# A third PSUM bank for decoded chunks, contiguous index rows, two products in other forms, and a new order

## The chip, the cores and the metric

The kernel runs on all 8 NeuronCores of one Trainium2 chip, two cores to each of the four sequences. Every core does the attention and the quantized linear stage for all 512 tokens of its sequence up to the point where only its own 256 rows are needed, and the last block (the "ghost" feed-forward) for its own rows alone. The cores don't talk to each other. The metric is the device time in microseconds of the slowest core.

## The reference, cut to what matters

```python
x = x + attn(layernorm(x))       # 16 heads of 32, 8 KV heads; per token, random sin/cos features, no softmax
x = x + xattn(layernorm(x), side, ctx)   # two int8-style linears: smooth factors, row scales, round, product, silu(gate)*up
x = x + ffn(layernorm(x))        # w = lut[idx]; silu(x @ Wg.T) * (x @ Wu.T) @ Wd.T, inner width 1376
# x: (4, 512, 512) f32; side: (4, 512, 512); ctx: (4, 512, 256)
# lut: 16 floats; gate_idx, up_idx: (1376, 512) int32; down_idx: (512, 1376) int32
```

The three weight matrices of the feed-forward are given as int32 indices into a table of 16 values and have to be decoded on the chip.

## The kernel before, in words

**The decoding.** The indices are cut into 33 chunks of up to 128 x 512: gate and up in turn (22), then down (11). Two chunks make a pair. A pair goes through five hands: SyncE loads the int32 indices (`load_idx`, letter A), ScalarE turns them to bytes (`compact`, B) and spills them to memory (C on ScalarE), SyncE reads them back replicated into four partition quarters (`replicate`, C on SyncE), and VectorE makes four feature tiles of them by one xor each (`features`, D, L742; a ring of 7 tiles). TensorE decodes a chunk in four steps (`decode`, x, L986), each of 8 products of 128 rows x 32 columns, four of which lie side by side in the array and write the four partition quarters of a PSUM bank. ScalarE copies the bank to f16 (`high`, E), TensorE subtracts that copy in PSUM by one 128 x 128 product with minus identity (`remainder`, F, L1015), and ScalarE copies what is left as the low half (`low`, G). From chunk 22 (`DIRECT_FROM`) VectorE subtracts instead and F issues nothing. `cb` has two banks, so the decode of chunk k waits for the low half of chunk k-2.

**The rest.** Letters t and I: transposes of normalized x and the products for q, k and v, four token tiles of 4 steps. Q to Y: per tile the rotation, the features, scores (U, 64 products of 32 x 32), mask, mix (W, 64 more) and the split of the result in two f16 halves (X, Y). Z: output product, four tiles in the four banks of `fb`. 0 to 4: residual, statistics and the second normalization. 5 to 9 and !: the column peaks and smooth factors. @, #: scaling of weights (VectorE and GpSimd) and x. $ to &: row scales. (, _: rounding by adding MAGIC on ScalarE in f32. ), `: f32 transposes on TensorE (L1117); *, {: copies to bf16 with MAGIC subtracted. +: the integer products; , to /: results and statistics. =: transposes of the third normalization. ~, d, e: gate, up and down products of the 11 inner tiles, with hidden rows made by ScalarE (silu), VectorE and GpSimd between them. f: the last residual (L961) and the stores.

**What sets the order.** Each engine runs a list written out by hand as a string of such letters (`MERGE`, L66 to L87); every letter takes the next step of its kind. Semaphores alone tie the lists together. A wait therefore holds everything behind it on its engine. On SyncE that goes for DMA issues: `replicate` waits for a spill, `load_idx` for a compaction three pairs back, and `context` (p, L470) for the last attention output, because its target lies in the attention's buffers.

Of the kernel before, what the change touches and what calls it, by code (L numbers as in the profile page):

```python
# [39 lines left out]
QMAX = 127.0  # L40
EPS_Q = 1e-6
# [13 lines left out]
DIRECT_FROM = 22  # L55
R = 32
QUARTERS = P // R
GROUPS = LUT // QUARTERS
# [9 lines left out]
        "acbagbgbbhhcaaAAAicilAcAAjmCljACAjjCAlhAnAAlnAAmmCkknmnACACAokkCAAoAAACCoApAoAAACACAACApACCCACCff"  # L68
    ),
    "Pool": (  # L70
        "qqqNqMONMONOMNOM22228@@@@8@@@@::ddddddddddd"
    ),
# [58 lines left out]
def numbers(first, second=None):  # L131
# [5 lines left out]

STEPS = {
# [4 lines left out]
    "e": ("down", numbers(OC)), "f": ("y", numbers(OWN_TILES)), "g": ("bias_load", numbers(2)), "h": ("const_load", numbers(3)),  # L143
# [36 lines left out]
def decoder_kernel(nc, xperm, xnat, side, sideT, ctx_w, ctxT, wqkv, bqkv, wo, bo, rmat, lut, gidx, uidx, didx,  # L180
                   cosN, sinN, mask, ident, quarter, solve, flip, out):
    with ExitStack() as ctx:
# [144 lines left out]
        wT_in, id_in = sem("wT_in"), sem("id_in")  # L327
# [31 lines left out]
        y_ready, y_done, out_done = sem("y_ready"), sem("y_done"), sem("out_done")  # L359
# [12 lines left out]

        def ffn_bank(n):
            return fb[:, n % 4, :]
# [14 lines left out]
        def _(sp):  # L389

            def load_idx(k):
# [4 lines left out]
                dst = idx_raw[:, j % RAW, columns * i:columns * i + columns]  # L396
                if k < GU_CHUNKS:
# [30 lines left out]
            def step(kind, b, m):  # L428
# [46 lines left out]
                elif kind == "y":  # L475
                    sp.wait_ge(y_done, m + 1)
                    sp.dma_start(out[m * P:(m + 1) * P, :], xa[:, m, :]).then_inc(out_done, 16)
# [777 lines left out]
```

## Time and profile before

| what | value |
|---|---|
| time, median of 3 runs | 217.37 us (217.34 to 217.87) |
| profiled execution: time / span of its slowest core | 216.87 us / 215.1 us |
| spans of the 8 cores | 209.4 to 215.1 us |
| TensorE busy | 181.1 us, 84% |
| VectorE busy | 147.8 us, 69% |
| ScalarE / GpSimd busy | 104.3 / 63.7 us |
| moved by DMA | 29.98 MB, 139 GB/s on average |

The busy share is an average over four parts: the start (to about 19 us), the attention (to 84 us), the quantized stage (to 154 us) and the feed-forward. Windows of the trace show each by itself. All numbers are of core 4, the slowest of the profiled execution, in us from the start of its span.

### The profile page before, as it was taken

The page shows a single profiled execution, that of the slowest core. Times are in us where ns is not written, and L with a number is a line of the kernel's source. Part 1 is how long each engine was busy: PE and PEld are TensorE (multiplying, and loading weights), DVE is VectorE, ACT ScalarE, POOL GpSimd, SP SyncE. Part 2 cuts the span into 40 slices and gives each one's busy share as a digit, 9 for nine tenths or more (in the row PEclk, how much of TensorE's full clock was granted, in tenths as well). Part 3 has the DMA queues.
Part 4 walks back from the last instruction along what each step waited for, and adds up shares of the span by engine and source line. Part 5 has one row for each costly group of instructions (what it writes and reads, how often), then busy time and mean ns, then how long its engine had stood idle before and what let it go on. Part 6 is the DMA issues. An engine that isn't in the chain of part 4 may idle for free.

```text
span 215.1 us, 5319 instructions; the slowest of 8 cores (209.4 to 215.1 us)
## 1 busy us (share of the span) xinstructions
PE 181.1 (84%) x2212; PEld 99.1 (46%) x2214; DVE 147.8 (69%) x280; ACT 104.3 (48%) x176; POOL 63.7 (30%) x55
## 2 busy tenths in 40 slices
PE   0249679999495888989885999989999999999993
PEld 0114244445263454434333634343488746659641
DVE  1079758979967688789896999999708640630442
ACT  2184656538346464157548886585662230121320
POOL 5020699998770000131352002400203110121010
PEclk9999999999979999999999999999999999999999
DMA  5994288798859846951996527200035300010002
GB/s 122 260 334 109 33 222 201 186 274 206 185 109 307 221 147 197 223 150 52 244 321 263 195 101 222 99 3 0 27 123 174 98 3 0 5 61 0 3 0 98
DMA packets 28834, 29.98 MB, mean 139 GB/s; under 512 B 7623, under 2 KB 21576, under 8 KB 28810
## 3 DMA queue, kind: packets, MB, share of 16 engines
q1 hardware_dynamic: 26362, 27.52, 45.7%
q10 hardware_dynamic: 2448, 2.13, 3.0%
q8 instruction: 17, 0.28, 0.5%
q14 instruction: 7, 0.06, 0.1%
HBM read 26.46 MB, written 3.18 MB: 138 GB/s over the span
## 4 chain that ended last, share of the span: by engine, by line
PE 49%; DVE 18%; DMA 14%; ACT 7%; issue 6%; SPq 2%; POOL 2%; DVEq 0%; ACTq 0%; POOLq 0%
PE fb L977 20%; PE cb L986 12%; PE qb L977 6%; DMA home<-side 5%; DMA region<-wqkv 5%; DVE features L742 3%; DMA idx_rep<-idx_scr 3%; PE qb L1080 2%; DMA idx_scr<-idx_code 2%; PE qb L1117 2%; PE qb L1069 2%; DVE home L930 2%; ACT wqkv_h L603 1%; DVE home L856 1%; DVE small L903 1%
## 5 line engine op out<-in xcount | busy, mean ns | idle before, releaser
L986 PE MATMUL cb<-features,table 128*32 128x512 fp8e5 (+1 forms) x1056 | 62.6, 377 | 4.8 <-ACT gate_l L594 4.0
L742 DVE TENSOR_SCALAR features<-idx_rep,flip_sb 128x2048 uint16<-128x2048 uint16 (+2 forms) x68 | 49.8, 764 | 2.0 <-DMA idx_rep<-idx_scr 2.0
L986 PEld LDWEIGHTS cb<-features,table 128*32 128x32 f16 x1056 | 25.1, 96 | 35.2 <-issue 11.8
L977 PE MATMUL fb<-wqkv_h,xnT 128*128 128x512 f16 x64 | 21.8, 407 | 9.5 <-DVE xnT L774 5.7
L544 POOL TENSOR_TENSOR home<-sil,home 128x256 f16<-128x256 f32 (+1 forms) x11 | 7.4, 668 | 47.2 <-ACT home L563 47.2
L957 DVE TENSOR_TENSOR sil<-sil,fb 128x256 f32<-128x256 f32 (+1 forms) x11 | 4.6, 417 | 22.4 <-PE fb L977 16.9
L517 POOL TENSOR_TENSOR rn<-rn,mhalf 128x24 f32<-128x24 f32 x4 | 19.1, 4778 | 0.0
L489 POOL TENSOR_TENSOR rstdq<-rstdq,mhalf 128x1 f32<-128x1 f32 x6 | 5.0, 846 | 43.0 <-DVE rstdq L705 43.0
L576 ACT ACTIVATE idx_code<-idx_raw 128x1024 uint8<-128x1024 int32 (+2 forms) x17 | 17.2, 1013 | 0.8 <-DMA idx_raw<-didx 0.8
L977 PEld LDWEIGHTS fb<-wqkv_h,xnT 128*128 128x128 f16 x64 | 6.6, 103 | 19.3 <-DVE xnT L774 6.1
L977 PE MATMUL qb<-down,home 128*128 128x512 f16 (+1 forms) x66 | 15.2, 379 | 0.0
L977 PE MATMUL fb<-xnT,gate_h 128*128 128x256 f16 (+1 forms) x88 | 14.9, 273 | 0.0
L977 PE MATMUL fb<-xnT,up_h 128*128 128x256 f16 (+1 forms) x88 | 14.7, 273 | 0.0
L690 ACT ACTIVATE sil<-fb 128x256 f32<-128x256 f32 (+1 forms) x11 | 4.2, 381 | 19.2 <-PE fb L977 19.2
L824 DVE TENSOR_TENSOR down<-cb,down 128x512 f16<-128x512 f32 (+1 forms) x11 | 7.5, 685 | 8.1 <-ACT down L594 8.1
L977 PE MATMUL fb<-wqkv_l,xnT 128*128 128x512 f16 x32 | 12.9, 404 | 0.0
L977 PE MATMUL fb<-xnT,up_l 128*128 128x256 f16 (+1 forms) x44 | 12.0, 273 | 0.0
L977 PE MATMUL fb<-xnT,gate_l 128*128 128x256 f16 (+1 forms) x44 | 12.0, 273 | 0.0
L526 POOL TENSOR_TENSOR region<-region,sin_sb 128x384 f32<-128x384 f32 x8 | 10.0, 1275 | 2.6 <-ACT region L623 2.4
L531 POOL TENSOR_TENSOR small<-small,phalf 128x4 f32<-128x4 f32 x2 | 3.5, 1730 | 24.1 <-DVE small L873 24.1
L594 ACT ACTIVATE down<-cb 128x512 f16<-128x512 f32 (+1 forms) x11 | 6.6, 596 | 8.3 <-PE cb L986 8.2
L977 PE MATMUL fb<-wo_h,region 128*128 128x512 f16 x32 | 10.2, 379 | 0.0
(145 smaller groups left out, 329.4 us busy)
## 6 DMA issues: line engine op xcount, KB each, us to landing
idx_rep<-idx_scr SPq DMA_DIRECT2D x15, 512.0 KB, 5.1
idx_raw<-didx SPq DMA_DIRECT2D x11, 256.0 KB, 7.8
idx_raw<-gidx SPq DMA_DIRECT2D x10, 256.0 KB, 5.3
idx_raw<-uidx SPq DMA_DIRECT2D x10, 256.0 KB, 6.3
region<-wqkv SPq DMA_DIRECT2D x4, 512.0 KB, 10.3
idx_scr<-idx_code ACTq DMA_DIRECT2D x15, 128.0 KB, 3.6
xa<-xperm SPq DMA_DIRECT2D x4, 256.0 KB, 9.3
home<-wo SPq DMA_DIRECT2D x4, 256.0 KB, 6.9
```

The lines of the kernel that those rows point to most:

```text
L489: nc.gpsimd.tensor_tensor(rstd2[a][:, t:t + 1], rstd2[a][:, t:t + 1], mhalf[:, 0:1], ALU.pow).then_inc(rstd_ready[a], 1)
L517: nc.gpsimd.tensor_tensor(rn[:, m % 2], rn[:, m % 2], mhalf[:], ALU.pow).then_inc(rn_ready, 1)
L526: last = nc.gpsimd.tensor_tensor(half(qsin, a), half(q, 1 - a), half_row(sin_sb, m, a), ALU.mult)
L544: nc.gpsimd.tensor_tensor(hT[0:M, 1, m, :], sil[0:M, m % 2, :], hT[0:M, 0, m, :], ALU.subtract).then_inc(h_lo, 1)
L576: nc.scalar.activation(idx_code[:, b % CODES, 0:columns], idx_raw[:, b % RAW, 0:columns], ACT.Copy, scale=float(1 << CODE_SHIFT)).then_inc ...
L594: nc.scalar.activation(dst, src, ACT.Copy).then_inc((weight_hi, weight_lo[0])[part], 1)
L742: V.tensor_scalar(features[:, g % RING, 0:words], idx_rep[:, b % REPS, 0:words], flip_sb[:, m:m + 1], None, ALU.bitwise_xor).then_inc(feat ...
L824: V.tensor_tensor(dst, src, weight_target(b, 0)[0], ALU.subtract).then_inc(weight_lo[1], 1)
L930: V.scalar_tensor_tensor(out=quant[b].mixed[:, t % 2, :], in0=fb[:, t, :], scalar=small[:, 16 + t:17 + t], in1=quant[b].wrow, op0=ALU.mult ...
L957: V.tensor_tensor(sil[0:M, m % 2, :], sil[0:M, m % 2, :], ffn_bank(2 * m + 1)[0:M, 0:OWN], ALU.mult).then_inc(h_ready, 1)
L977: last = T.matmul(dst, a, b, start=start and n == 1, stop=stop and n == total)
L986: last = T.matmul(cb[R * q:R * q + R, k % 2, 0:columns], table[:, part, m, :], slot[:, pair * q + columns * i:pair * q + columns * i + col ...
```

## The change

- `THIRD_FROM = 16`: from chunk 16 on, decoded chunks go in turn to three banks, the third being the fourth bank of `fb`. Chunk k then waits for the low half of k-3. `FB_BANKS = 3`: all other users of `fb` share three banks, with waits that are new: the fourth output product for x1 of tile 0, the fourth x transpose for the first copy, the fourth integer product for the first result; in the feed-forward, gate m waits for the hidden row m-2 and up m for the silu of m-1.
- The indices are one array in which each chunk's columns are contiguous per partition: a gate or up chunk is 128 rows of 2 KB where it was 512 rows of 512 B.
- The subtraction (F) is four products of 128 rows x 32 columns, of the same form as the decoding.
- Rounding adds MAGIC + 0x6500, so that the low half word of the f32 is an f16 number; transposes ) and ` are f16 products of that half (every second element) with minus identity, and the copies multiply by -1 and subtract 1280.
- Down products are two letters, one for each output tile; the last residual and the store are in three parts (tile 0; two halves of tile 1).
- A semaphore for each of the two transposed side inputs.
- New order strings for all five queues.

```diff
 "SP": (
-  "acbagbgbbhhcaaAAAicilAcAAjmCljACAjjCAlhAnAAlnAAmmCkknmnACACAokkCAAoAAACCoApAoAAACACAACApACCCACCff"
+  "aabgcgbbbchahAaAciAliAcAjACAhjlAAjCAAmCAACAAmlkjCmnnlkAmnCnpkAAAAAkCooAAACAoCoAApACCCCACACAAACCfff"
 "Activation": (
-  "svuvwvsvuLKJsBCsuLJKBCuBCzJRKELTEBGzCJzLKGRTEXBGRETzCEBGXRGETCXBGCEXBE44BG4CGCE4GEBGCEBCGE?GEEBG__(_G_*C({{{{("
-  "*|*E-(-*G-BE-CGEGEBG?EGE(G__E_(_{{{{**|GEGEE<<>>EC~BE~CBddC~d~~dBEEd~Ed~~EdCd~d~~EdEdE"
+  "vswusvvuvKLJBCssuJLKBCBJzuCKRzELBECGTKJBRGzXCETBEGRGBTLCEXzRGTXEGECXEBCB4BG44GEG4ECGCEEGGBB?EGEC(G*_(_C*E_(_(*"
+  "{{{{*|BEC---G-EGBECGGE?EGGE(_E_*G__E{{{({|*GEBC<E><>E~B~dBdECE~d~Cd~~Edd~Ed~EE~dEd~d~d"
 "DVE": (
-  "qrvuqvrwvvqruNqMHyruMPNDDDDuMNDSPDzDDDMDNSVPDDVYSPDzVYDSzzDDYV}YDDDD012D0312D30512D0351253DD5D7D8DD9DD#@#[$][$"
-  "]^%[%^]&#[^&#]$^D{%{DD&D$D%,&,-}-5,D5-,5-D5D78DDD9D##$@@@@@%$[[]%&]D[[]^^]D^D{{{&^{DDDD,,..//::GGGGGGGGGGGGGGG"
-  "GGGGGGGGD;D;G>>ddDDdDDDGDDGdGdDGdDDDGdGDddddDDGDDGGff"
+  "qqrvrwuvvvuqMqrrHuyNMPDNDDDMuNPSDzDDDVDNMSPDDVDYzSPVDDYSzDDYVDzDDYDD}01}2D012301D3203155253DD5D7D8DDD9D##@$[%["
+  "$&]%#^#[&]D^]$$[%%^&]&D^{{DDDDD,,D--,,-555-5D7D8DDDD9D##@@@@$@%[&[[][$]^]]^DD^%^{{{{&DDGGGGGGGGGGGGGGGGGGGGGGG"
+  "D,D./,:./;:GD;DDDG>>dDDdDGdDGddDGDDdDGGDdDDDddGGdGdfff"
 "PE": (
-  "tIItIIIIItItIIIIQxxxxxxxxIFIIIQFUxxxxxxxUWFQxxxxxWUFQFxxxxxxWUxxFWxxxxZZZZFFxxxxxxFxxxx6FxxxxFxx!xFxxxxxxFxxxx"
-  "F``)xx``)|+)++x)xF+xxxFxxxxF6xxxxxFx!xxFxxxxFxxx``F)`xx`)|++xxxxFxxxxxxxxx==xxxx~~ddd~d~de~~xxxxxxxxxxxxxxxx~e"
-  "ddee~edee~ddd~~xxxxxxxxxxxxeeee"
+  "ttIIIIIIItItIIIIQxxxxxxxxFIIIUIQxFWxxxxxxxFUQxFxxxxWUQxFxxxWUxFxxxWxxFxZZZZxxFxxxxFxxxxxxF6xxxFxFxx!xxxxFxxxF)"
+  "xx)`xx`xFx)x``)|++x++xFxxxxFxx6xxxxFxxxxF!xxFxxxxxxx)xF``xx``x|+)Fxx+xxxxxxxxx=xx=xxxxxx~d~d~d~~'edded~'~dxxxx"
+  "xxxxxxxxxxxxxxxx~e'd~ed~'de~d'e'e'e'eee'''"
...
+        def decoded(k):
+            if k < THIRD_FROM:
+                return cb[:, k % 2, :]
+            turn = (k - THIRD_FROM) % 3
+            return cb[:, turn - 1, :] if turn else fb[:, FB_BANKS, :]
...
+                start = sum(chunk_columns(c) for c in range(k))
+                sp.dma_start(idx_raw[:, j % RAW, columns * i:columns * i + columns],
+                             indices[:, start:start + columns]).then_inc(idx_in[j % RAW], 16)
...
-                    T.matmul(cb[0:rows, b % 2, 0:columns], minus_id[0:rows, 0:rows], dst, start=False, stop=True,
-                             skip_group_check=True).then_inc(remainder_ready, 1)
+                    for q in range(QUARTERS):
+                        last = T.matmul(decoded(b)[R * q:R * q + R, 0:columns], minus_id[0:rows, R * q:R * q + R], dst, start=False,
+                                        stop=True, skip_group_check=True)
+                    last.then_inc(remainder_ready, 1)
...
-                        last = T.transpose(bank[:, P * k:P * k + P], quant[b].operands[r][i][:, t, P * k:P * k + P], id32[:])
+                        low_half = quant[b].operands[r][i][:, t, P * k:P * k + P].bitcast(F16)[:, 0:2 * P:2]
+                        last = T.matmul(bank[:, P * k:P * k + P], low_half, minus_id[:], start=True, stop=True)
...
-                    pe.wait_ge(xqT_done, n)
+                    pe.wait_ge(xqT_done, n if r or t > 1 else t + FB_BANKS)
+                    if t >= FB_BANKS:
+                        pe.wait_ge(scaled, n - FB_BANKS)
...
-                    if m >= 2:
-                        pe.wait_ge((silu_ready, h_ready)[w], m - 1)
+                    if w == 0 and m >= 2:
+                        pe.wait_ge(h_ready, m - 1)
+                    elif w == 1 and m >= 1:
+                        pe.wait_ge(silu_ready, m)
```

Step numbers in what follows count from 0 within a letter, as the order string gives them out.

## Rows read from the trace of the kernel before

**Rows 1.** Windows of core 4: stretch and width, busy time of each engine, clock, DMA share, GB/s.
```profile
19.30:39.00 19.70, 16.30 (x77) 7.77 (x78) 14.67 (x32) 10.46 (x16) 15.68 (x9) 1.00 0.58 139
39.00:62.00 23.00, 20.09 (x352) 10.92 (x351) 21.73 (x26) 11.01 (x19) 20.54 (x10) 0.93 0.82 204
62.00:84.00 22.00, 17.87 (x473) 10.22 (x472) 15.28 (x20) 13.69 (x22) 1.36 (x1) 0.99 0.70 194
84.00:107.00 23.00, 21.21 (x193) 9.25 (x192) 20.27 (x43) 11.38 (x17) 5.33 (x5) 1.00 0.66 177
107.00:117.00 10.00, 6.82 (x98) 2.79 (x96) 7.92 (x23) 5.77 (x10) 4.27 (x3) 1.00 0.94 323
117.00:154.00 37.00, 34.74 (x421) 16.64 (x422) 35.59 (x88) 26.75 (x52) 4.76 (x5) 1.00 0.28 92
154.00:211.70 57.70, 57.67 (x588) 38.76 (x586) 23.45 (x39) 16.17 (x36) 7.35 (x11) 1.00 0.15 46
```

**Rows 2.** Chain that ended last (start, length, what): feed-forward, transposes, decoding.
```profile
153.11 1.02 PE qb L1138 x8
154.13 1.84 PE cb L986 x32
155.97 11.90 PE fb L977 x108
...
171.78 7.02 PE cb L986 x128
```

**Rows 3.** Timeline of TensorE around one subtraction: start, length, instruction.
```profile
104.31 0.39 PE L1015 MATMUL cb<-gate_h,minus_id 128*128 128x512 f16 x1
104.64 1.05 PE L986 MATMUL cb<-features,table 128*32 128x512 fp8e5 x16
```

**Rows 4.** Timeline of TensorE, ScalarE and VectorE in the start; idle and releaser in brackets.
```profile
13.56 0.61 PE L977 MATMUL fb<-wqkv_h,xnT 128*128 128x512 f16 x1 [5.67 <-DVE xnT L774]
19.34 0.39 PE L977 MATMUL fb<-wqkv_h,xnT 128*128 128x512 f16 x1 [0.46 <-DVE wqkv_l L754]
...
5.85 0.81 ACT L557 ACTIVATE xa<-xa,nmra,rstda 128x512 f32<-128x512 f32 x1 [3.83 <-DVE nmra L710]
10.59 1.06 ACT L603 ACTIVATE wqkv_h<-region 128x1024 f16<-128x1024 f32 x1 [3.93 <-DMA region<-wqkv]
13.94 1.47 ACT L599 ACTIVATE bias_h<-region 33x1536 f16<-33x1536 f32 x1
...
16.27 1.75 DVE L764 SCALAR_TENSOR_TENSOR bias_h<-region,bias_h 1x1536 f16<-1x1536 f32 x1
```

**Rows 5.** Who waited for whom: us in total, times, longest.
```profile
PE cb L986 <- ACT gate_l L594: 4.0, 3, 3.2
PE qb L1069 <- ACT region L639: 2.9, 1, 2.9
PE qb L1069 <- issue: 2.8, 1, 2.8
POOL home L539 <- DMA home<-side: 3.1, 1, 3.1
```

**Rows 6.** Groups by line and shape, VectorE: busy, mean ns of one, idle before.
```profile
L742 DVE TENSOR_SCALAR features<-idx_rep,flip_sb 128x2048 uint16<-128x2048 uint16 x60 | 45.5, 790 | 2.0 <-DMA idx_rep<-idx_scr 2.0
L842 DVE TENSOR_REDUCE small<-home 128x4 f32<-128x2048 f32 x1 | 2.3, 2276 | 0.0
L842 DVE TENSOR_REDUCE small<-region 128x2 f32<-128x1024 f32 x1 | 1.2, 1212 | 0.0
```

**Rows 7.** Timeline of SyncE's queue (L411 replicate, L472 context), and the chain's side load.
```profile
83.28 1.21 SPq L411 DMA_DIRECT2D idx_rep<-idx_scr  x1
103.01 0.64 SPq L472 DMA_DIRECT2D region<-ctxT  x1
...
104.29 10.05 DMA home<-side
```

**Rows 8.** SyncE's queue at the end: the two stores.
```profile
211.78 1.00 SPq L477 DMA_DIRECT2D out<-xa  x2
```

More of the change, by code:

```diff
@@ L40 @@
 QMAX = 127.0
+OFFSET = 0x6500
+OFFSET_HALF = 1280.0
 EPS_Q = 1e-6
@@ L959, in step @@
                 elif kind == "y":
-                    dve.wait_ge(y_ready, n)
-                    V.scalar_tensor_tensor(out=xa[:, m, :], in0=qb[:, m, :], scalar=1.0 / WSCALE ** 2, in1=xa[:, m, :],
-                                           op0=ALU.mult, op1=ALU.add).then_inc(y_done, 1)
+                    _, tile, col = Y_PARTS[m]
+                    dve.wait_ge(y_ready[tile], 1)
+                    V.scalar_tensor_tensor(out=xa[:, tile, col], in0=qb[:, tile, col], scalar=1.0 / WSCALE ** 2,
+                                           in1=xa[:, tile, col], op0=ALU.mult, op1=ALU.add).then_inc(y_done, 1)
             for kind, b, m in order("DVE"):
@@ L985, in decode @@
                     for q in range(QUARTERS):
-                        last = T.matmul(cb[R * q:R * q + R, k % 2, 0:columns], table[:, part, m, :],
+                        last = T.matmul(decoded(k)[R * q:R * q + R, 0:columns], table[:, part, m, :],
                                         slot[:, pair * q + columns * i:pair * q + columns * i + columns],
@@ L1087, in step @@
                         pe.wait_ge(o_lo, TILES * (b + 1))
+                    if m >= FB_BANKS:
+                        pe.wait_ge(x1_ready, m - FB_BANKS + 1)
                     row = slice(P * m, P * m + P)
-                    T.matmul(fb[:, m, :], ones2[:], bias_h[:, NQKV:NQKV + D], start=True, stop=False)
-                    product(fb[:, m, :], [(oT_h[:, c, row], oT_l[:, c, row], wo_h[:, c, :], wo_l[:, c, :])
+                    T.matmul(fb[:, m % FB_BANKS, :], ones2[:], bias_h[:, NQKV:NQKV + D], start=True, stop=False)
+                    product(fb[:, m % FB_BANKS, :], [(oT_h[:, c, row], oT_l[:, c, row], wo_h[:, c, :], wo_l[:, c, :])
                                           for c in range(4)], start=False).then_inc(attn_ready, 1)
@@ L1132, in step @@
                         x_cols = quant[b].intsT[r][0][:, k, P * t:P * t + P]
-                        last = T.matmul(fb[:, t, :], x_cols, quant[b].intsT[r][1][:, k, :], start=(k == 0), stop=(k == kd - 1))
+                        last = T.matmul(fb[:, t % FB_BANKS, :], x_cols, quant[b].intsT[r][1][:, k, :], start=(k == 0), stop=(k == kd - 1))
                     last.then_inc(int_ready, 1)
@@ L1160, in step @@
                     wait_low(GU_CHUNKS + m)
-                    M = WIDTH[m]
-                    for t in range(OWN_TILES):
-                        row = slice(P * t, P * t + P)
-                        last = product(qb[:, t, :], [(hT[0:M, 0, m, row], hT[0:M, 1, m, row], down_h[0:M, m, :], down_l[0:M, m, :])],
-                                       start=m == 0, stop=m == OC - 1)
-                        if m == OC - 1:
-                            last.then_inc(y_ready, 1)
+                    M, row = WIDTH[m], slice(P * b, P * b + P)
+                    last = product(qb[:, b, :], [(hT[0:M, 0, m, row], hT[0:M, 1, m, row], down_h[0:M, m, :], down_l[0:M, m, :])],
+                                   start=m == 0, stop=m == OC - 1)
+                    if m == OC - 1:
+                        last.then_inc(y_ready[b], 1)
             for kind, b, m in order("PE"):
@@ L1215 @@
         "lut": host(inputs["L0_ffn_lut"]),
-        "gidx": quarters(np.asarray(inputs["L0_ffn_gate_idx"]).T),
-        "uidx": quarters(np.asarray(inputs["L0_ffn_up_idx"]).T),
-        "didx": quarters(np.asarray(inputs["L0_ffn_down_idx"]).T),
+        "indices": host(np.concatenate([by_chunk[k] for k in range(CHUNKS)], axis=1)),
         "solve": host(solve),
```

67 lines of the change are left out of this document (37 added, 30 removed).

## The prediction

> **What bounds the kernel now.** First the windows [rows 1], read for idle time: width less the busy time of an engine. From 154.0 to 211.7 TensorE is busy 57.67 of 57.70 us: the end is set by TensorE's work alone. Before that nothing is so plain. From 19.3 to 154.0 (134.7 us) TensorE is busy 117.0 (the sum of its six entries), idle 17.7, and VectorE is busy 115.5, idle 19.2. By stage TensorE idles 3.4, 2.9, 4.1, 1.8, 3.2, 2.3 us and VectorE 5.0, 1.3, 6.7, 2.7, 2.1, 1.4. So the attention (39 to 84) is a chain that goes back and forth, and from 84 on VectorE, idle 6.2 of 70 us, is as much a bound as TensorE, idle 7.3. Second the list of waits [rows 5], for what the idle time was: 4.0 us in which the decode waited for a low half (3.2 of it once, at 112 us), 2.9 us for the sine before a score, 2.8 us of issue in the middle of the 64 small products of a score, and 3.1 us in which GpSimd waited for the last side tile. Third the chain that ended last [rows 2], for the pace of the long runs.
>
> So the change is worth what it does to three things: the time at which the feed-forward's transposes (=) end, 154.1 us; the TensorE work left after them; the tail of 3.4 us from TensorE's end to the end of the span (215.1). The profiled execution took 216.87, 1.8 more than its span, and 0.5 less than the median, 217.37.
>
> **Work left after the transposes.** Sixteen decode steps take 7.02 us and four take 1.84 [rows 2]: 5.18/12 = 0.432 a step, and 0.11 for going into and out of a run. In the old string 100 of the 132 steps stand before the second "=", in the new 106. Six steps less: -2.6 us. Three banks suffice for gate and up: a silu or hidden row has one product group (12 products at 11.90/108 = 0.11, 1.3 us) to be made in; the new waits cost nothing unless VectorE or ScalarE stands at a feature or a high half longer than that, and the old run shows no TensorE idle there. Bounds of this term: -2.7 (one run of decoding fewer) and -1.3 (one such wait comes uncovered, for a whole group).
>
> **Subtraction in column form.** Between decode steps the old one costs more than its 512 columns: it starts at 104.31, the next decode at 104.64, 0.33 against the 0.22 of a 512-column product (twice the 0.11 of a 256-column one), so 0.1 for each change of form [rows 3]. Counting changes of form between decode runs and everything else (small score products counted as everything else), the old string has 58; the new one has 52 with the new form and would have 80 with the old one. The four new products are half a decode step, 0.22: the same. Sum -0.6 us of TensorE's time, of which -0.5 is before "=". Bounds 0 and -3 (each of 22 at 0.14 if the old form costs that beside decodes on both sides).
>
> **Transposes.** 44 of 128 columns (20 of x, 24 of w). The f32 ones run at 1.02/8 = 0.128, 0.11 in longer sets. In f16 the streaming of 128 columns is a quarter of 0.22, 0.054. No row has a 128-column f16 load for each 128 columns streamed; the gate products load as often at 0.11 each. So 0.054 to 0.11 each, saving 0 to 2.4 us; I take 0.08, nearer to neither, -1.3 us. The copies after them keep shape and count. The trace's gate products, 0.11 us with a load of 128 columns each, don't show which of load and stream sets the pace. The Trainium skill's TensorE: Matmul & The Clock Gate, section LDWEIGHTS (loading the stationary operand), puts a load at columns/1.2 ns, 107 ns for 128: by it the f16 transposes gain nothing, and TensorE's work before "=" is 1.3 us more than in my sum. Gains and losses here move "=" only where TensorE, not VectorE, is late.
>
> Together TensorE has, before "=", +2.6 - 0.5 - 1.3 = +0.8 us to do. It has 17.7 idle there, so the work alone does not forbid an earlier "="; the chains decide it, stage by stage.
>
> **Start: +1.7.** The first q/k/v product began at 13.56, 1.9 us after the first weight conversion ended (10.59 + 1.06) [rows 4], because the normalization of x tile 0 had been done at 5.85. In the new ScalarE list it stands behind that conversion, and the bias conversion (1.47) and on VectorE the bias subtraction (1.75) stand before the split of tile 0. From the end of the conversion: 0.8 + 1.5 + 1.75 + 0.7 (the low half) = 4.7 us. The first product comes 2.8 later; an x tile ahead of the weights in the queue may add 0.7. In exchange the old hole at 19.34 (third weight part behind that same bias subtraction) goes. The first product lasts 0.61 us, the one at 19.34 only 0.39: early ones are 0.22 slower. If twelve of them (half of the tile) are so again, q/k/v of tile 0, whose third part began at 19.34, begins that part at 13.6 + 2.8 + 12 x (0.22 + 0.22) = 21.7, some 2.3 later; if they run at full pace, the weights set it, 0.7 later. Range 0 to +3.
>
> **Attention: -1.5.** The wait of 2.9 before score 1 [rows 5] goes: mix 0 and one more decode step (1.5 us) now stand before it, and VectorE's turn rounding (S) no longer stands behind feature 4, which waits for replicated indices (2.0 us in all for such waits [rows 6]). Index loads with 2 KB rows help the same wait. What is then late is the issue time within the small products (2.8), which nothing in the change touches, and 0.4 more of TensorE's work (a seventh subtraction, two more changes of form). -3 to +1.
>
> **Output product to spread: +0.8.** From the last attention output to the smooth factors VectorE now makes 11 features where it made 13 (-1.4), but both column peaks of the weights (2.28 and 1.21) [rows 6] come in: +2.1, against 2.7 of idle in 84 to 107, some of which it fills. SyncE: the load of the transposed context (512 KB) is issued at the last attention output instead of at 103.0 [rows 7], and behind it now stand one x tile, five index chunks, the last x tile and replicate 6 (issued at 83.28 before, now some 4 us later). Ahead of the last x tile are then 2 MB; it is wanted 12 us after the attention's end. At 250 GB/s it lands in 10.6. Range -0.5 to +3.
>
> **Quantized stage: -3.2.** VectorE has 22 features instead of 23 and one peak less: -0.7 - 1.2. The fourth side tile was issued at 104.29, behind replicates 7 and 8, and took 10.05 us; GpSimd's last scaling waited 3.1 for it, and VectorE idles 2.1 in 107 to 117. Its place now is behind replicate 8 alone, whose spill is no longer behind the normalizations, and the context load is away: 4 us earlier, and it lands sooner, so that wait goes (-2.1). The 3.2 us TensorE wait was ScalarE standing at a compaction whose indices hadn't landed; these too are loaded earlier. That is -4.0 for VectorE. TensorE, idle 5.5 from 107 to 154, has five more steps there (+2.2, transposes and changes of form give back 1.6) and can't be run without gaps. The new wait of the fourth integer product (for result 0) finds five features before result 0 on VectorE, 3.7 us, against three products, a decode step and two copies on the other side, about as long. I take -3.2; range -5 to +0.5.
>
> **Tail: 0.** Tile 0's residual goes under the last three down products. Two halves follow, 0.4 each instead of one of 0.7, and two issues of 0.5 [rows 8] as before. -0.3 to +0.3.
>
> **Sum.** "=" moves by +1.7 - 1.5 + 0.8 - 3.2 = -2.2; the work after it is 2.7 less (the last change of form included); 216.87 - 4.9 = 212.0, at the median 212.5. The likeliest case's own range: 210.0 to 214.8.
>
> **Rivals.**
> (a) The stage before "=" gives nothing: late start and peaks eat what the side tile gives. For it: VectorE does the same set of steps before "=", and GpSimd, ScalarE no less. Only the 2.7 remain: 214.7. Against: the two longest waits have plain causes that the new lists take away.
> (b) Slower: SyncE's stop at the context load. All that feeds decoding and residual then queues behind 512 KB, and the last x tile comes after 2 MB. It decides when the queue moves less than 2.25 MB in some 9 us after the attention, 240 GB/s: 84 to 107 shows 177, 62 to 84 194, with the engines 0.66 to 0.70 busy; 107 to 117 shows 323 with 2 KB rows [rows 1]. At 150 GB/s the x tile lands 17.6 us after the attention, 5.7 late, with feature 24 behind it, and VectorE can't make it up: 212.5 + 5.7 = 218.2.
> (c) More: the start isn't later (the first weights arrive later than the normalization chain takes, or the pace is full at once), TensorE's gaps before "=" halve: a further 4 us, 208.5.
> (d) The third bank and new forms do nothing: the decode waits were for ScalarE's order and not for a bank. It changes the sum by under 1 us, since hardly anything of it is booked there.
>
> **Chances.** Forecast 0.50, (a) 0.20, (b) 0.13, (c) 0.15, rest 0.02. Faster by over 0.3% (0.65 us, about what can be told from no change): 0.81; within: 0.06; slower: 0.13. Range, with most of (a) and (c) and the edge of (b) in: 208.6 to 216.8.
>
> **What would show it.** "=" ends near 152; TensorE has about 55 us without a gap after it; the first q/k/v product starts at 16 to 17 and not 13.6; no wait of GpSimd for the side tile, no 3 us decode wait; the replicate issue after the context near 87. Wrong if feed-forward products wait for silu or hidden rows, if x1 of tile 3 waits for its DMA, or if the f16 transposes come at 0.11 each and "=" is late by TensorE.

## The result

The changed kernel takes 210.4 us (median of 4 runs) where the kernel before takes 217.4: a ratio of 0.964, 95% interval 0.958 to 0.971, so 3.6% faster. Measured again beside the first experiments it was 209.3 us, ratio 0.963 (0.958 to 0.968). The forecast was 212.5; the time lies inside the range, but the 7 us did not come from where the forecast put them. The profiled execution of the changed kernel took 209.62 us against 216.87, so 7.25 less, and its slowest core is core 0 (the others are up to 5.2 us faster).

From the page of the changed kernel: the busy time of each engine.

```profile
PE 178.9 (86%) x2278; PEld 97.0 (47%) x2280; DVE 147.4 (71%) x281; ACT 103.0 (50%) x176; POOL 61.0 (29%) x55
```

The engines do nearly the same work as before (TensorE 181.1, VectorE 147.8 before). What went is waiting. Where it went is seen in windows cut at the same points of the program in both traces: first q/k/v product, first rotation product, first output product, first spread of factors, first integer product, end of the last transposes (=), end of the last down product. First core 0 of the changed kernel, with the columns of [rows 1]:

```profile
15.30:38.20 22.90, 19.49 (x87) 8.91 (x88) 17.01 (x34) 10.70 (x16) 13.87 (x9) 1.00 0.63 175
38.20:78.10 39.90, 37.32 (x846) 19.71 (x844) 37.16 (x48) 25.22 (x40) 22.37 (x10) 1.00 0.71 202
78.10:101.90 23.80, 21.74 (x224) 9.85 (x220) 22.07 (x43) 12.39 (x19) 4.60 (x5) 1.00 0.76 235
101.90:119.50 17.60, 14.41 (x172) 6.64 (x170) 16.23 (x39) 12.81 (x22) 4.21 (x3) 0.81 0.63 193
119.50:150.00 30.50, 28.99 (x416) 12.77 (x420) 29.03 (x74) 20.72 (x42) 4.95 (x5) 1.00 0.28 98
150.00:204.70 54.70, 54.70 (x538) 37.66 (x538) 19.34 (x36) 14.19 (x33) 7.51 (x11) 1.00 0.11 34
```

And core 4 of the kernel before, cut at the same points (the windows of [rows 1] were cut elsewhere; the last of them, from 154.0 to 211.7, serves here too):

```profile
38.40:83.80 45.40, 38.36 (x824) 21.30 (x822) 37.41 (x46) 25.26 (x39) 22.50 (x10) 0.96 0.76 200
83.80:106.60 22.80, 21.01 (x193) 8.96 (x190) 20.07 (x43) 11.35 (x17) 5.33 (x5) 1.00 0.64 175
106.60:121.90 15.30, 11.76 (x144) 6.67 (x146) 13.22 (x35) 10.20 (x18) 4.27 (x3) 1.00 0.77 256
121.90:154.10 32.20, 30.30 (x380) 13.20 (x384) 30.69 (x76) 22.47 (x45) 4.76 (x5) 1.00 0.27 88
```

Width less TensorE's entry is its idle time. In the attention (second window of the changed kernel, first of the kernel before) the width falls from 45.4 to 39.9: 1.0 less busy, and idle falls from 7.0 to 2.6. After the last transposes TensorE is busy without a gap in both. The stage of core 0 from 101.9 on has the granted clock at 0.81; the other cores are needed to read it. So here are medians over the eight cores of each profiled execution, in us, worked out from the start of the first instruction of each part:

| stretch | before | after | after, again | change (first two) |
|---|---|---|---|---|
| to the first q/k/v product | 11.7 | 13.9 | 14.4 | +2.2 |
| to the first rotation | 24.8 | 23.1 | 23.1 | -1.7 |
| attention, to the first output product | 44.1 | 38.7 | 39.0 | -5.3 |
| to the first spread | 22.6 | 23.7 | 23.9 | +1.1 |
| to the first integer product | 15.3 | 15.9 | 16.1 | +0.6 |
| to the end of = | 32.5 | 30.7 | 30.7 | -1.8 |
| to the last down product | 57.5 | 54.7 | 54.7 | -2.8 |

By the slowest cores (4 before, 0 after), the same sum reads -0.2 up to the rotation (+1.7 and -1.9), -5.5 for the attention, +1.0 to the spread, +0.6 from there to the end of =, -2.9 for the work left, and -0.3 for the tail (3.4 to 3.1 us): -7.3, which is the difference of the profiled times.

Two readings of the changed kernel (core 0) go with this. The start (start, length, instruction, idle and releaser in brackets; ScalarE, VectorE, TensorE):

```profile
9.65 1.06 ACT L610 ACTIVATE wqkv_h<-region 128x1024 f16<-128x1024 f32 x1 [7.63 <-DMA region<-wqkv]
10.61 0.80 ACT L564 ACTIVATE xa<-xa,nmra,rstda 128x512 f32<-128x512 f32 x1
11.32 1.47 ACT L606 ACTIVATE bias_h<-region 33x1536 f16<-33x1536 f32 x1
12.81 1.75 DVE L771 SCALAR_TENSOR_TENSOR bias_h<-region,bias_h 1x1536 f16<-1x1536 f32 x1 [0.78 <-ACT bias_h L606]
14.59 0.69 DVE L781 TENSOR_TENSOR xnT<-qb,xnT 128x512 f16<-128x512 f32 x1
15.34 0.61 PE L985 MATMUL fb<-wqkv_h,xnT 128*128 128x512 f16 x1 [0.20 <-DVE xnT L781]
```

This is the chain that the prediction wrote down, step for step, 4.6 us from the end of the conversion (10.71) to the product. But the chain of waits then has `PE fb L985 x24` for 6.58 us: 24 products with no hole between, where the kernel before had one at 19.34 [rows 4]. On core 0 the first six of them start 0.40 to 0.43 us apart and the others 0.22, so that the third weight part begins at 19.2, no later than before.

The waits (who for whom: us in total, times, longest):

```profile
ACT idx_code L583 <- DMA idx_raw<-indices: 8.2, 2, 7.4
POOL home L546 <- DMA home<-side: 0.5, 1, 0.5
PE fb L1136 <- ACT home L663: 2.7, 2, 1.8
```

The wait of 3.1 us for the side tile [rows 5] is down to 0.5. In its place ScalarE stands 7.4 us at a compaction whose indices are queued behind the context load: that is the place of rival (b), at a far smaller price. The 3.2 us decode wait of [rows 5] is gone; instead TensorE waits 2.7 us for the rounded rows before it can transpose them (L1136).

In some executions the cores of one die, or of both, ran several per cent longer at a lower clock; the ratios leave these out, and of the profiled executions of peak_w_early and mix0_after_score1, where it was one die, only the other's cores are read for times.

### The profile page after: what moved, and what is told of

Same layout as the page of the kernel before. It is cut to its first block, busy times and chain, and to the rows that moved or that the text cites. A ratio compares the mean times of both kernels' runs of the same rounds, so it can differ in the third digit from the quotient of the medians.

```text
span 207.8 us, 5466 instructions; the slowest of 8 cores (202.6 to 207.8 us)
## 1 busy us (share of the span) xinstructions
PE 178.9 (86%) x2278; PEld 97.0 (47%) x2280; DVE 147.4 (71%) x281; ACT 103.0 (50%) x176; POOL 61.0 (29%) x55
## 4 chain that ended last, share of the span: by engine, by line
PE 45%; DVE 28%; DMA 11%; ACT 7%; issue 5%; SPq 2%; DVEq 0%; ACTq 0%
PE fb L985 17%; PE cb L994 13%; DVE features L749 9%; PE qb L985 7%; DMA region<-wqkv 4%; DMA idx_raw<-indices 4%; DMA idx_rep<-idx_scr 4%; DVE small L910 2%; PE fb L994 2%; DVE home L937 1%; DVE region L811 1%; PE qb L1094 1%; PE qb L1083 1%; PE cb L1028 1%; ACT home L663 1%
## 5 line engine op out<-in xcount | busy, mean ns | idle before, releaser
L994 PE MATMUL cb<-features,table 128*32 128x512 fp8e5 (+1 forms) x864 | 55.2, 386 | 3.2 <-issue 1.6
L994 PEld LDWEIGHTS cb<-features,table 128*32 128x32 f16 x864 | 21.5, 97 | 27.4 <-issue 8.6
L985 PE MATMUL fb<-wqkv_h,xnT 128*128 128x512 f16 x64 | 20.9, 394 | 3.6 <-ACT home L623 1.9
L524 POOL TENSOR_TENSOR rn<-rn,mhalf 128x24 f32<-128x24 f32 x4 | 17.6, 4394 | 0.1
L496 POOL TENSOR_TENSOR rstdq<-rstdq,mhalf 128x1 f32<-128x1 f32 x6 | 4.1, 690 | 39.7 <-DVE rstdq L712 39.7
L985 PE MATMUL qb<-down,home 128*128 128x512 f16 (+1 forms) x66 | 15.6, 379 | 0.0
L985 PE MATMUL fb<-xnT,gate_h 128*128 128x256 f16 (+1 forms) x88 | 15.0, 273 | 0.0
L985 PE MATMUL fb<-xnT,up_h 128*128 128x256 f16 (+1 forms) x88 | 15.0, 273 | 0.0
L1038 PE MATMUL qb<-id,xa 128*128 128x128 f32 x16 | 3.4, 352 | 12.9 <-ACT xa L564 12.9
L985 PE MATMUL fb<-wqkv_l,xnT 128*128 128x512 f16 x32 | 12.6, 395 | 0.0
L985 PEld LDWEIGHTS fb<-wqkv_h,xnT 128*128 128x128 f16 x64 | 6.4, 101 | 12.7 <-issue 3.9
L697 ACT ACTIVATE sil<-fb 128x256 f32<-128x256 f32 (+1 forms) x11 | 4.2, 382 | 16.3 <-PE fb L985 15.7
L994 PE MATMUL fb<-features,table 128*32 128x512 fp8e5 x192 | 12.1, 380 | 0.0
L985 PE MATMUL fb<-xnT,up_l 128*128 128x256 f16 (+1 forms) x44 | 12.0, 273 | 0.0
L985 PE MATMUL fb<-xnT,gate_l 128*128 128x256 f16 (+1 forms) x44 | 12.0, 273 | 0.0
L533 POOL TENSOR_TENSOR region<-region,sin_sb 128x384 f32<-128x384 f32 x8 | 10.5, 1333 | 2.6 <-ACT region L630 2.4
L570 ACT ACTIVATE home<-sil 128x256 f16<-128x256 f32 (+1 forms) x11 | 4.4, 413 | 12.0 <-DVE sil L964 12.0
```

The source lines that it names most:

```text
L496: nc.gpsimd.tensor_tensor(rstd2[a][:, t:t + 1], rstd2[a][:, t:t + 1], mhalf[:, 0:1], ALU.pow).then_inc(rstd_ready[a], 1)
L524: nc.gpsimd.tensor_tensor(rn[:, m % 2], rn[:, m % 2], mhalf[:], ALU.pow).then_inc(rn_ready, 1)
L533: last = nc.gpsimd.tensor_tensor(half(qsin, a), half(q, 1 - a), half_row(sin_sb, m, a), ALU.mult)
L570: nc.scalar.activation(hT[0:M, 0, u, :], sil[0:M, u % 2, :], ACT.Copy).then_inc(h_hi, 1)
L697: nc.scalar.activation(sil[0:M, m % 2, :], ffn_bank(2 * m)[0:M, 0:OWN], ACT.Silu, scale=1.0 / WSCALE).then_inc(silu_ready, 1)
L985: last = T.matmul(dst, a, b, start=start and n == 1, stop=stop and n == total)
```

## Experiments

All ratios are to the kernel before, measured on the same chip; its time there was 216.9 to 217.6 us. The changed kernel stands at 0.963 to 0.964. "Stage" means the table above, medians over the cores.

### The changed kernel again: after_again

No edit.

> The changed kernel once more, to have it beside the others of this call. Both theories: ratio to the kernel before 0.964, about 209.5 us.

Measured: 209.3 us, 0.963 (0.958 to 0.968). The stages repeat within 0.3 us except for the start (0.6). What follows is read against both.

### Forms and rows alone: forms_old_order

```diff
 # the kernel before, its order strings, two banks, and of the change only:
-T.matmul(cb[0:rows, b % 2, 0:columns], minus_id[0:rows, 0:rows], dst, start=False, stop=True, ...
+for q in range(QUARTERS):
+    last = T.matmul(cb[R * q:R * q + R, b % 2, 0:columns], minus_id[0:rows, R * q:R * q + R], dst, ...
-last = T.transpose(bank[...], quant[b].operands[r][i][:, t, P * k:P * k + P], id32[:])
+last = T.matmul(bank[...], low_half, minus_id[:], start=True, stop=True)
+sp.dma_start(idx_raw[...], indices[:, start:start + columns])   # contiguous rows
```

> The kernel before with its old order and its two banks, but with the subtraction in column form, the f16 transposes and the contiguous index rows. Theory 1 (the order made the gain: TensorE's and VectorE's holes in the attention closed): it gains only what the forms save on the path, about 0.8 us for 8 fewer changes of form and at most 1.3 for the transposes, 215.5 to 217; attention's end (first output product) at most 1 us earlier than before. Theory 2 (the shorter index loads and the forms made it, the order only fits them): it gets most of the 7.5 us, 210 to 212, with the attention 4 to 5 us shorter.

Measured: 214.1 us, 0.986 (0.982 to 0.991), 3.0 us less. Start, attention and the work after = keep their old widths (36.0 to the rotation, 43.7, 57.5); the gain is in the quantized stage, 15.3 to 13.9 and 32.5 to 32.1. So the 5.3 us of the attention are not the forms', nor the indices'.

### New order up to the attention's end, or from there on: new_then_old and old_then_new

```diff
 # new_then_old: forms_old_order with each string's head taken from the new one, up to the first Z (TensorE), the fourth
 # X and Y (ScalarE, VectorE) and the fourth n (SyncE); the rest in the old order
 "PE": "ttIIIIIIItItIIIIQxxxxxxxxFIIIUIQxFWxxxxxxxFUQxFxxxxWUQxFxxxWUxFxxxWxxFx" + "ZZZZFFxxxxxxFxxxx6F..."
 # old_then_new: the changed kernel (third bank) with heads from the old order, the rest new
```

> As forms_old_order, but every queue follows the new order until the attention's end and what is left of the old order after it (still two banks for decoding, four of fb). Theory 1: the attention (first rotation product to first output product) falls from 44 to about 39 us, and most of that is still there at the end: 211 to 213. Theory 2: no more than 1 us better than forms_old_order.

Measured: 212.9 us, 0.980 (0.974 to 0.985). The attention takes 39.0 us.

> The changed kernel (three banks, all forms), old order until the attention's end, what is left of the new order after it. Theory 1: attention 43 to 44 us, the feed-forward's products begin with six fewer decode steps left: 213 to 215. Theory 2: within 1 us of the changed kernel.

Measured: 213.1 us, 0.981 (0.977 to 0.985). The attention takes 43.6 us, the work after = 54.7.

So the attention's gain belongs to its own order, and the work after = to the new tail of the strings, each wherever it is put. In the time of the slowest core, against forms_old_order, they bring 0.7% and 0.6% alone (the intervals touch) but 2.3% together. In new_then_old part of the attention's gain is given back right behind it: to the spread it takes 25.8 instead of 22.4. The cause of that stays open; a slowest core that changes from run to run is in it too. The new tail was only run together with the third bank.

### The issue time in the attention: mix0_after_score1 and spaced_mixes

The median core before loses 3.9 us of TensorE time in the attention to gaps that the profile calls issue, the changed kernel 0.6 (0.7 again), new_then_old 0.8, but old_then_new 3.4 and forms_old_order 3.6. Two edits try what in the order does it.

```diff
 # mix0_after_score1: the changed kernel, mix 0 (W) put back behind score 1 (U)
-"PE": QxFWxxxxxxxFUQ    "Activation": GzXCETB
+"PE": QxFxxxxxxxFUWQ    "Activation": GzCETXB
 # spaced_mixes: forms_old_order, three decode steps between mix 1 (W) and score 2 (U)
-"PE": QxxxxxWUFQ
+"PE": QxxWxxxUFQ
```

> The changed kernel with mix 0 moved back behind score 1, as the old order had it, and ScalarE's high half behind the sine; nothing else. If the old order's issue gap in score 2 (median 3.8 us, against 0.6 in the changed kernel) comes from 128 small products in a row so soon after others: the gap comes back, 2 to 4 us, and the attention goes from 38.8 to 42 or more. Rival, the gap belongs to something else in the old order: the gap stays under 1.5 us, attention at most 1 us longer from the wait for the sine.

Measured: one execution that can be compared, 215.1 us where the changed kernel takes 209.3; too few for a ratio. On cores 4 to 7 the attention takes 42.2 to 44.3 us and the issue time is 3.3 to 4.6 us. Core 4, waits of TensorE from 38 to 84:

```profile
PE cb L994 <- issue: 2.5, 1, 2.5
PE qb L1083 <- issue: 1.3, 1, 1.3
PE fb L1072 <- issue: 0.8, 1, 0.8
```

One letter moved by nine places, with the copy that follows it on ScalarE, brings back 4 of the 5.3 us. The gaps come at three places now, none of them at the instruction where the kernel before had its longest.

> forms_old_order with one change: mix 1 stands three decode steps ahead of score 2 instead of right before it. If the issue gap comes from the run of small products: it shrinks from 3.6 to under 1.5 us, attention 41 to 42 instead of 43.7. Rival: gap where it was in the instruction stream, 3 to 4 us.

Measured: 214.5 us, 0.989 (0.984 to 0.993), no better than forms_old_order; issue time 3.7. So the rival of that expectation holds: three decode steps between the two runs of small products do not help. What decides is the count of products. The gap of the kernel before lies ahead of the last 28 of the 64 products of score 2 on all eight cores. In forms_old_order, on core 2 as before, it lies ahead of the last 37. Kernel before, then forms_old_order:

```profile
63.93 0.72 PE L1069 MATMUL qb<-region 32*32 32x64 f32 x36
68.60 0.64 PE L1069 MATMUL qb<-region 32*32 32x64 f32 x28 [3.95 <-issue]
```

```profile
62.88 0.60 PE L1068 MATMUL qb<-region 32*32 32x64 f32 x27
68.01 1.28 PE L1068 MATMUL qb<-region 32*32 32x64 f32 x37 [4.52 <-issue]
```

Three subtractions stand ahead of it, each now of four products instead of one. These nine products more have moved the gap by nine products, away from its instruction, and its number in TensorE's list is the same: windows from the start of the span to the end of the gap hold 593 products in both. Kernel before (core 2), forms_old_order (core 2), the gap of 1.3 of mix0_after_score1 (core 4, its number is 593), the changed kernel (core 0):

```profile
0.00:68.59 68.59, 48.27 (x593) 24.60 (x593) 49.77 (x76) 36.22 (x51) 41.00 (x31) 0.98 0.78 204
0.00:68.00 68.00, 47.67 (x593) 23.64 (x593) 49.75 (x76) 36.45 (x51) 41.77 (x31) 1.00 0.76 207
0.00:66.47 66.47, 47.09 (x592) 23.66 (x593) 49.75 (x75) 37.80 (x54) 39.70 (x31) 1.00 0.72 207
0.00:75.14 75.14, 56.06 (x846) 28.37 (x846) 59.11 (x89) 42.26 (x61) 39.69 (x31) 1.00 0.72 204
```

The last is the gap behind the 22nd product of a run of 24 for decoding, on five of eight cores of the changed kernel and on all eight of mix0_after_score1:

```profile
71.94 1.58 PE L994 MATMUL cb<-features,table 128*32 128x512 fp8e5 x22
75.15 0.39 PE L994 MATMUL cb<-features,table 128*32 128x512 fp8e5 x2 [1.63 <-issue]
```

All 181 such gaps over 0.15 us, in the fourteen profiled executions with their eight cores each, stand ahead of product 467, 593 or 594, 720, 846 or 847, and four of them ahead of 1620. From one of these places to the next, up to 847, there are 126 or 127 products, each with its weight load: some 256 instructions. And the profile has DMA packets of a kind "instruction", of 16384 bytes each on queue 8; the changed kernel's core 0 has 18 in its span. In the gap of 3.95 us above, which began at 64.65, one starts between 66.1 and 66.3 (`--dma` of that window):

```profile
q8 instruction: 1, 0.02, 30.6%
```

The gap ends 2.4 us behind its start. In the attention such a transfer starts 2.2 to 4.0 us before the end of every one of the gaps, 2.5 in the median. So TensorE waits there for its own next instructions; that is inferred from place and time, as no run changed the transfers themselves. It also says what the order does. Between products 467 and 594 the kernel before has mix 1 and 36 products of score 2, and TensorE is through them in 3.25 us; in the changed kernel other products stand there and take 5.7 us (medians). The next block's transfer starts 3.7 us after product 467 in the one and 1.4 us in the other, and 2.4 us more are needed: too late by 2.9 us in the one, in time in the other. Moving decode steps inside that block, as spaced_mixes did, does not make it longer. Why the transfer starts later in the old order, no run shows.

### The forms, one at a time: old_subtraction, f32_transposes, strided_indices

Each is the changed kernel with one part undone.

```diff
 # old_subtraction
-for q in range(QUARTERS):
-    last = T.matmul(decoded(b)[R * q:R * q + R, 0:columns], minus_id[0:rows, R * q:R * q + R], dst, ...
+T.matmul(decoded(b)[0:rows, 0:columns], minus_id[0:rows, 0:rows], dst, ...
```

> The changed kernel with the subtraction as one 128 x 128 product again. Changes of form go from 52 to 80. If each costs TensorE 0.1 us and TensorE sets the pace: +2.8 us over the changed kernel (ratio to before 0.976 instead of 0.964), more than half of it before the last transposes. Rival, TensorE has room where the subtractions stand (VectorE sets the pace there): under +1 us.

Measured: 211.9 us, 0.976 (0.970 to 0.983), some 2.7 us more than the changed kernel. The timeline shows the price. Here (core 4) the next decode starts 0.32 behind the subtraction:

```profile
71.08 0.39 PE L1027 MATMUL cb<-up_h,minus_id 128*128 128x512 f16 x1
71.40 1.48 PE L994 MATMUL cb<-features,table 128*32 128x512 fp8e5 x24
```

in the changed kernel (core 0) 0.22:

```profile
67.64 0.39 PE L1028 MATMUL cb<-gate_h,minus_id 128*32 128x512 f16 x4
67.86 1.58 PE L994 MATMUL cb<-features,table 128*32 128x512 fp8e5 x24
```

0.1 for a change of form, as at 104.31 in [rows 3]; 28 more changes are 2.8 us. The estimate from one pair of rows agrees with the measured time, whose interval is some 1.5 us to either side.

```diff
 # f32_transposes
-low_half = quant[b].operands[r][i][:, t, P * k:P * k + P].bitcast(F16)[:, 0:2 * P:2]
-last = T.matmul(bank[:, P * k:P * k + P], low_half, minus_id[:], start=True, stop=True)
+last = T.transpose(bank[:, P * k:P * k + P], quant[b].operands[r][i][:, t, P * k:P * k + P], id32[:])
```

> The changed kernel with the 44 transposes of the quantized stage in f32 again, copies as before. If a 128-column f16 product takes 0.08 or less, the two transpose stretches get 1.3 to 2.4 us longer and the time 1 to 2.5. Rival, the load of 128 columns sets 0.107 us for each: no difference, within 0.3 us.

Measured: 210.8 us, 0.971 (0.964 to 0.978): some 1.6 us more, though the intervals touch those of the changed kernel. Timelines of TensorE, f32_transposes (core 4), then the changed kernel (core 0), eight transposes each and the four after them:

```profile
113.97 1.09 PE L1135 MATMUL qb<-id,home 128*128 128x128 f32 x8
114.90 0.60 PE L1135 MATMUL fb<-id,home 128*128 128x128 f32 x4
```

```profile
117.64 0.62 PE L1136 MATMUL qb<-minus_id,home 128*128 128x128 f16 x8
118.10 0.39 PE L1136 MATMUL fb<-minus_id,home 128*128 128x128 f16 x4
```

Start to start 0.93/8 = 0.116 in f32 and 0.46/8 = 0.058 in f16. The weight loads of those eight f16 transposes begin within 0.45 us too, so a load of 128 f16 columns, of every second element at that, is hidden at 0.058. The Trainium skill's TensorE: Matmul & The Clock Gate, section LDWEIGHTS (loading the stationary operand), has a load last 107 ns; single loads here are that long (98 to 119 ns on average), but by this trace they overlap and set no pace. The forecast took 0.08, and 44 transposes at 0.058 less each are 2.6 us less work for TensorE. The time got less of it. By the medians the two stretches with the transposes are only 0.6 and 0.2 us longer than in the changed kernel (16.4 and 30.8), and the attention, which the edit does not touch, is 1.1 longer, all of it issue time (1.7 for 0.6).

```diff
 # strided_indices
-sp.dma_start(idx_raw[...], indices[:, start:start + columns])
+sp.dma_start(dst.rearrange("p (k n) -> p k n", k=KD),
+             (gidx, uidx)[w].rearrange("(k p) n -> p k n", p=P)[:, :, P * u:P * u + WIDTH[u]])   # 512 B rows
```

> The changed kernel with gate and up indices loaded from the old arrays, 512 rows of 512 B a chunk. If the queue's rate matters after the attention, where five index chunks stand ahead of the last x tile: compaction and x1 wait longer and the stage from output product to spread grows by 1 to 3 us. Rival, loads are hidden: within 0.3 us.

Measured: 211.0 us, 0.973 (0.967 to 0.980), some 2.1 us more. The attention is hardly longer (39.3), the stretch to the spread is (25.8 for 23.7). There ScalarE's waits for indices grow, from 7.8 to 8.9 us in the median, and VectorE's for an x tile from 0.8 to 1.3. They grow most on core 5:

```profile
ACT idx_code L588 <- DMA idx_raw<-uidx: 9.7, 2, 9.1
```

where the changed kernel's core 5 has 6.8 as the longest. Contiguous rows pay where the queue is fullest, behind the context load, and not in the attention, where the forecast had looked for them.

### The index wait behind the context: context_later

```diff
 "SP":
-nCnpkAAAAAkCoo
+nCnkAAAApAkCoo
```

> The changed kernel with SyncE's load of the transposed context behind four of the five index chunks that follow it, so that these no longer wait for the last attention output. In the trace ScalarE waits 7.4 us for those indices and with it the normalization of tile 0 and a low half. If that wait is on the path: output product to spread 23.7 to about 22.5, total -1 us. Rival: VectorE now waits for the context's column peak (its load comes 1 MB later) or was the bound anyway: within 0.3 us or slower by up to 1.

Measured: 213.1 us, 0.979 (0.972 to 0.986), some 3.3 us more instead of 1 less. Core 1, waits from 75 to 92:

```profile
ACT home L564 <- DVE nmrq L717: 7.9, 1, 7.9
DVE small L849 <- DMA region<-ctxT: 4.1, 1, 4.1
ACT idx_code L583 <- DMA idx_raw<-indices: 3.0, 1, 3.0
```

The index wait went down as meant, but VectorE's column peak of the context stands in the list ahead of the statistics of the second normalization, so 4.1 us of waiting there became 7.9 for ScalarE, and to the spread it takes 29.9 us. The 7.4 us wait of ScalarE is the cheaper one. A wait on an engine with room to spare was exchanged for one on the engine that has none.

### A column peak moved out of the stage: peak_w_early

```diff
-"SP": CmnnlkAmnCnp      "DVE": YVDzDDYDD}01
+"SP": CmnnnnlkAmCp      "DVE": YVDz}DDYDD01
```

> The changed kernel with the column peak of the side weights (2.28 us on VectorE) back inside the attention, two features ahead of the last output split, and the last two transposed side tiles loaded some 10 us sooner. If VectorE, idle 2.5 of 69.4 us between the output products and the last transposes, sets that stage: the stage gets 2.3 us shorter, the attention up to 1.2 longer, total -1 us or better against the changed kernel (ratio about 0.959). Rival, TensorE sets it: nothing gained, or up to 1.2 us lost.

Measured: 0.978 (0.973 to 0.982), some 3 us more. Windows of core 6, attention and the stretch to the spread:

```profile
37.10:76.90 39.80, 37.58 (x847) 19.77 (x846) 39.28 (x49) 26.42 (x42) 22.40 (x10) 1.00 0.70 208
76.90:100.00 23.10, 21.74 (x221) 9.74 (x221) 19.80 (x42) 11.16 (x18) 4.60 (x5) 1.00 0.81 257
```

VectorE has some 2 us less to do behind the attention, and the stretch is hardly shorter (23.1 to 24.2 on cores 4 to 7, 23.7 before the edit). In the attention VectorE is now busy 39.3 of 39.8 us, and the output product waits 1.2 us for its last split. So the stretch to the spread is not bounded by VectorE's sum of work, and the attention is: it has no room for 2.3 us. On the four cores together the attention is 2.3 us longer (41.0 for 38.7 in the median), of which 1.1 is issue time.

### Six decode steps back behind =: six_steps_after

```diff
 "PE":
-xxxxxxxxx=xx=xxxxxx~
+xxx=xx=xxxxxxxxxxxx~
```

> The changed kernel with six of its decode steps put back behind the last transposes (3, 2 and 12 steps around them instead of 9, 2 and 6). If VectorE's chain sets the last transposes: they come at the same time (within 0.5 us) and the end is 2.6 us later. Rival, TensorE sets them: they come 2.6 us earlier and the end doesn't move.

Measured: 215.5 us, 0.993 (0.989 to 0.997), some 6.3 us more. The work after = grows by 2.6, as forecast. But = itself ends 1.5 us later, not earlier, with six steps fewer ahead of it. TensorE, core 4, from 116 to 149:

```profile
PE qb L1159 <- ACT home L564: 4.8, 2, 2.9
```

Both sets of transposes now wait for normalized rows, 2.9 and 1.9 us; in the changed kernel decode steps fill that wait (0.3 in all). The first set comes when it did, 27.7 us after the first integer product (28.0 before the edit). The second comes 1.2 later, because ScalarE's list has, ahead of the second normalization (L564), the copy of a decoded chunk whose steps now stand behind the first =. ScalarE, core 4:

```profile
145.37 0.60 ACT L601 ACTIVATE down<-cb 128x512 f16<-128x512 f32 x1 [1.74 <-PE cb L994]
...
146.34 0.81 ACT L564 ACTIVATE home<-xa,nmrq,rstdq 128x512 f32<-128x512 f32 x1
```

The steps that were moved ahead of = cost nothing there. The medians explain 4.1 of the 6.3 us. The slowest core, 0, has more: its attention takes 42.5 us, with one issue gap of 2.7 ahead of product 847; and behind the two waits its granted clock falls, as on cores 1 and 2, which makes = and the work after it about 1 us longer each than on cores 3 to 7. Core 0, where core 4 has 1.00 in the same window:

```profile
149.00:160.00 11.00, 9.11 (x117) 4.59 (x114) 2.55 (x4) 2.98 (x5) 0.00 (x0) 0.76 0.24 81
```

## Why the prediction was right or wrong

**Start, +1.7: the mechanism right, the end of it wrong.** The first product comes at 15.3 instead of 13.6 on the slowest cores (+2.2 on the median), by the chain as written. But the term was to be +1.7 for the rotation too, and that comes no later (38.2 against 38.4; +0.4 in medians). The step that failed is the choice to let twelve products be 0.22 slower again. On core 0 six were, and the third weight part began at 19.2, not at 21.7; the hole in front of it is gone.

**Attention, -1.5: wrong by 4.** Of the -5.5, 2.0 is the wait for the sine (2.9 [rows 5] to 1.0), which the forecast had seen. The sentence that failed is that the issue time (2.8) is something "which nothing in the change touches". It went from 4.1 to 1.6 on the cores compared (3.9 to 0.6 in medians: 3.3 of the 5.3 us), and mix0_after_score1 shows that one letter of the order carries it. The list of waits names it plainly; it was taken for a property of the small products, and it goes by which products stand between two places in TensorE's list. The last 1.0 is TensorE's busy time in this stretch, with the clock at 0.96 before and 1.00 after.

**Output product to spread, +0.8: right** (+1.0, +1.1 in medians). Rival (b) is half there: the indices do wait behind the context, but the x tile comes nearly in time (VectorE waits 0.5 for it on core 0, at most 1.8, on core 6), for the cores' windows show 235 to 246 GB/s in this stretch, just about the 240 that the forecast named as its point of decision. The arrivals of 10.6 and 17.6 us written down for 250 and 150 GB/s do not follow from 2.25 MB, which take 9.0 to 9.4 and 15.0 to 15.7; rival (b) was priced some 2 us too high by it.

**Quantized stage, -3.2: the mechanism right, three terms mis-sized.** By the slowest cores +0.6, by medians -1.2, by core 4 in both (15.30 + 32.20 and, in the changed kernel below, 15.10 + 30.70) -1.7.

```profile
99.00:114.10 15.10, 11.71 (x172) 5.72 (x169) 14.86 (x38) 12.28 (x22) 4.17 (x3) 1.00 0.60 204
```

The prediction's terms are VectorE's, so take core 4 from the first spread to VectorE's last step of the third statistics, for which = waits. Before, then changed:

```profile
106.60:152.30 45.70, 40.26 (x503) 18.85 (x505) 43.11 (x108) 31.25 (x60) 9.04 (x8) 1.00 0.44 148
99.00:142.70 43.70, 39.26 (x566) 17.89 (x562) 42.94 (x108) 31.92 (x61) 9.12 (x8) 1.00 0.39 129
```

The waits did go, as forecast: VectorE's idle time falls from 2.6 to 0.8 us, by 1.8 where 2.1 was booked. But its work is 43.1 and 42.9 us where 1.9 less was booked. Both order strings have 23 features from the factors (9) to the last shift (;), not 22 in the new one (+0.7). One low half more is VectorE's there (+0.7). The third was not on the list: one scaling takes 1.7 us instead of 0.7, while two smaller ones take 0.6 less together. VectorE and GpSimd of the changed kernel, core 0:

```profile
103.70 2.95 POOL L546 TENSOR_TENSOR home<-home 128x512 f32<-128x512 f32 x2 [2.40 <-ACT home L657]
...
103.79 1.72 DVE L900 TENSOR_TENSOR home<-home 128x512 f32<-128x512 f32 x1
```

and of the kernel before, core 4:

```profile
108.40 3.01 POOL L539 TENSOR_TENSOR home<-home 128x512 f32<-128x512 f32 x2 [2.27 <-ACT home L650]
...
108.36 0.69 DVE L893 TENSOR_TENSOR home<-home 128x512 f32<-128x512 f32 x1
```

-4.0 + 0.7 + 0.7 + 1.0 - 0.6 = -2.2, and the windows have -2.0; = ends 0.3 later behind them than before. On core 0 the clock, 0.81 over the stretch against 1.00 on core 4, adds 2.7 us of TensorE time (14.41 against 11.71).

**Work left after =, -2.7: right** (-2.9 and -2.8). six_steps_after gives the term by itself. The share of the third bank is not shown: the new string cannot run with two banks, since the decodes of chunks 22 and 23 would then wait for subtractions that stand behind them in TensorE's list. Of rival (d) the half that speaks of the forms falls with forms_old_order (1.4% by forms and rows alone); the half that speaks of the bank stays open.

**Tail, 0: -0.3.**

The forecast's two large misses, -4.0 and +3.8 by the slowest cores, nearly cancelled, and that is luck; of the 2.4 us by which the sum (-4.9) falls short of -7.3, 1.9 are the start's. Rival (c), 208.5, is as near in time as the forecast, but not by its conditions: the first product is later, and the pace is not full at once. The gaps ahead of = that it wanted halved fell in the attention; TensorE's idle time from there to the end of = did not (medians 5.7 us before, 6.6 after).

## What to carry to other kernels

Idle time that a profile calls issue can depend on where a run of small instructions stands. Count the products ahead of the gap, in two kernels with different lists: where the number stays and the instruction changes, the engine waits for its instructions, and it can help to keep two runs of small products out of one stretch of 127. Try the order before taking such a gap as fixed. Before a wait is shifted to another engine, compare how idle the two are: ScalarE's 7.4 us wait for indices cost less than VectorE's 4.1 for the context, and six decode steps cost nothing in front of a wait and 2.6 us behind it. Count repeated instructions on the loaded engine up to the mark that is being predicted, in both lists; one feature of 0.74 us and one low half of 0.68 were 1.4 of the 4.0 us booked for VectorE.

## What the runs showed of the hardware

Who starts first of VectorE and GpSimd matters to 1 us. In all eight cores of the kernel before, VectorE's scaling of two SBUF operands starts some 0.04 us ahead of GpSimd's and takes 0.68 to 0.69; in all eight of the changed one it starts 0.09 behind and takes 1.72 to 1.73. One GpSimd scaling takes 1.26 by itself, and VectorE's 1.0 us more is most of one; GpSimd's own takes 1.78 where VectorE is first. The race follows the order of the quantized stage: 0.69 in new_then_old and forms_old_order, 1.72 in old_then_new. And peak_w_early has both in one program: on cores 2 and 3 VectorE starts within 0.01 of GpSimd and takes 0.68 to 0.69, on the other six 0.09 behind and takes 1.72 to 1.73. The Trainium skill's SBUF — State Buffer, section SBUF: two separate sides, says the same as a rule: the shared ports are an exclusive lock, held by whoever starts first for its whole instruction. The trace agrees for the side that starts second. No run swapped the two letters of VectorE's list alone (the second x scaling now stands ahead of the weights').

TensorE's instructions come in DMA packets of 16384 bytes, one for some 256 instructions, here 127 products with their weight loads. Where TensorE is through such a block in 3.25 us, it stood still for 2.6 to 4.0 us on every core of the kernel before, always ahead of the same product by number (594), until about 2.4 us behind the start of a packet.

An f16 transpose with a fresh 128-column load of every second element costs 0.058 us, half of the f32 one (0.116), and a change of form between column-tiled and full products 0.1 us, with some 2.7 us measured in the time of the kernel for 28 of them.
